# The first expert mixture's last chunk of tokens chosen and listed in two parts, with the logits' copy and the exponents' bias on ScalarE

## The chip, the cores and the metric

The kernel runs on one core of a Trainium2 chip. The metric is the device time of one launch in microseconds, the median of several executions. The engines are TensorE (PE; its weight loads are PEld), VectorE (DVE), ScalarE (ACT), GpSimd (POOL) and SyncE (SP), which here only issues transfers.

## The reference

Six layers follow each other, each with a residual and a layer norm behind it: an attention, a cross attention (x0 below), a mixture of 64 experts (moe), a linear attention, a second cross attention and a mixture of 7 experts. There are 2048 tokens of 128 numbers. The change lies at the seam of x0 and moe. What moe computes:

```python
logits = (x @ gate_w.T).astype(jnp.float32)          # 2048 x 64
probs = jax.nn.softmax(logits, axis=-1)
topk_p, topk_i = jax.lax.top_k(probs, TOP_K)         # 8 of 64 experts
topk_p = topk_p / jnp.sum(topk_p, axis=-1, keepdims=True)
flat_e = topk_i.reshape(-1)
onehot = jax.nn.one_hot(flat_e, NUM_EXPERTS, dtype=jnp.int32)
pos_all = jnp.cumsum(onehot, axis=0) - 1             # place of a token in its expert's queue
...
dispatch = dispatch.at[flat_e, pos].set(x_rep, mode='drop')   # CAPACITY = 32 per expert
g = jax.nn.silu(jnp.einsum('ech,eih->eci', dispatch, w_gate))
u = jnp.einsum('ech,eih->eci', dispatch, w_up)
y = jnp.einsum('eci,ehi->ech', g * u, w_down)
...
out = (y_tok * w[:, None]).reshape(T, TOP_K, H).sum(axis=1)
```

Only the first 32 tokens that choose an expert are used by it. The kernel therefore needs, for each expert, the list of its first 32 tokens.

## The kernel before

The 2048 tokens lie as 16 tiles of 128. x0 treats two tiles in a step and writes its loop by hand: in step e each engine does its part of several pairs of tiles, so the order on an engine is the order of the code. While x0 still runs, the choice of experts for moe begins, in four chunks of 4 tiles (G = 4, NC = 4). `next_chunks` (L349) says in which step a chunk starts: chunks 0 and 1 in step 6, chunk 2 in step 8, chunk 3 in step 10. Steps 8 to 10 are the tail of x0, in which few matmuls are left.

A chunk goes through these stations:

1. PE multiplies the turned tokens by the gate (`start_stage`, L509 to L516) into one PSUM bank.
2. DVE copies the 4 x 64 logits out of PSUM (L1129), takes the eight largest of each token (L1132), marks them (L1135), writes a key (a number that falls with the token's place) where a mark stands (L1137), and subtracts the largest logit from all (L1139). This is `choose_experts`.
3. PE turns the keys so that experts lie on partitions (`turn_keys`, L687); ACT copies them into `found8` (`keys_in`, L1555), behind the 32 best of the chunks before.
4. DVE lists the 32 best of these 288 keys in four rounds of eight (`first_tokens`, L1146 and L1149), alternating between the two buffers `found8`. Chunk 0 is listed in step 7, chunks 1 and 2 in step 9, chunk 3 in the function `moe` after x0.
5. ACT takes the exponent of the differences (`exp_logits`, L1546), DVE multiplies it with the mask of chosen experts (`expert_weights`, L1169, all four chunks at the head of `moe`).

Two halves of the batch lie on partitions 0 to 63 and 64 to 127; `first_of_both` merges their lists (PE L697, DVE L1158 and L1161), PE spreads the result (L703), DVE makes indices of it (L1258, L1260). Then POOL gathers the tokens, 16 indirect transfers (L1889) from a table `xw` in memory. A row of that table holds a token's 128 numbers and its 64 weights. SP writes the tokens' part from x (`write_rows`, L1959) and the weights' part from `wn` (`write_weights`, L1965, two transfers, one for each half), and POOL's first gather waits for the indices and for all six of these writes (`moe.rows`, L1887). The writes of the weights are issued when the last `expert_weights` is done (`moe.wn`, L1963).

PSUM has four banks called `one`, which PE takes in turn (`take`); a taker waits for the reader of four takes ago.

The rest of ACT's order in a step of x0 matters too: the exponents of the attention's scores (`probs`, L1565) for pairs 2e and 2e + 1, between them the copy of the turned tokens (`xT_out`, L1463), then the copies L1594 (`oTs`) and L1603 (`oraw`), on which PE waits for the outputs of the step.

Of the kernel before, what the change touches and what calls it, by code (L numbers as in the profile page):

```python
# [9 lines left out]
B, T, D, H = 32, 64, 128, 16  # L10
# [49 lines left out]
ROWS_WRITTEN = 6 * 16  # L60

# [58 lines left out]
def build(nc, d, out, upto=6):  # L120

    ctx = ExitStack()
    with ctx:
# [225 lines left out]
        def next_chunks(L, e):  # L349

            first = {4: (), 6: (0, 1)} if L == "x0" else {4: (0,), 6: (1,)}
            return {**first, 8: (2,), 10: (3,)}.get(e, ())
# [71 lines left out]
        def _(pe):  # L424
# [76 lines left out]
            def start_stage(L, ch):  # L501
# [7 lines left out]
                xt_wait(pe, L, ch)  # L509
# [3 lines left out]
                for i in range(G):  # L513
                    t0 = (ch * G + i) * P
                    last = mm(o[:, i * n:i * n + e], xT[:, t0:t0 + P], w, start=True, stop=True)
# [164 lines left out]
            def turn_keys(c):  # L680
# [3 lines left out]
                for i in range(G):  # L684
                    for u in range(2):
                        r = slice(T * u, T * u + T)
                        last = mm(o[r, i * T:i * T + T], rep[r, c * G + i, :], cst["ident"][r, r], start=True, stop=True,  # L687
# [3 lines left out]
            def moe():  # L691

                turn_keys(NC - 1)
                pe.wait_ge(S("moe.listed"), NC)
                o = take(pe, "one", "moe.both", "moe.best", 1)
                for u in range(2):
                    last = mm(o[0:E0, u * CAP:u * CAP + CAP], cst["ident"][:, u * E0:u * E0 + E0], found8[0][:, 0:CAP], start=True, stop=True,  # L697
# [253 lines left out]
        def _(dve):  # L951
# [77 lines left out]
            def attention(L):  # L1029
# [44 lines left out]
                for i in steps(L):  # L1074
# [29 lines left out]
                    if L == "x0" and "moe" in SEQ:  # L1104
# [4 lines left out]
                        elif e == 9:  # L1109
                            first_tokens(1)  # L1110
                            first_tokens(2)
                    if L == "x1" and e - 2 == NQ - 1:
                        dve_ln_b(dve, L, e - 2, 2)
                    for c in next_chunks(L, e):
                        start_stage(after(L), c)
# [9 lines left out]
            def choose_experts(g):  # L1125

                t = slice(g * G, g * G + G)
                dve.wait_ge(S("moe.lg_psum"), g + 1)
                v.tensor_copy(lg[:, t, :], slot_of["moe", "lg", g][:, 0:G * E0].rearrange("p (g e) -> p g e", g=G)).then_inc(S("moe.lg"), 1)  # L1129
                dve.wait_ge(S("moe.lg"), g + 1)  # L1130
                for k in range(g * G, g * G + G):
                    last = v.max(m8[:, k, :], lg[:, k, :])  # L1132
                link(last)
                for k in range(g * G, g * G + G):
                    last = v.match_replace(rep[:, k, :], m8[:, k, :], lg[:, k, :], MARK)  # L1135
                link(last)
                v.scalar_tensor_tensor(out=rep[:, t, :], in0=rep[:, t, :], scalar=MARK, in1=cst["first_key"][:, t].unsqueeze(2).to_broadcast([P, G, E0]),  # L1137
                                       op0=ALU.is_equal, op1=ALU.mult).then_inc(S("moe.sel"), 1)
# [26 lines left out]
            def expert_weights(g):  # L1165
# [913 lines left out]
```

## Time and profile before

| | us |
|---|---|
| median of 3 runs | 599.12 |
| lowest, highest | 597.77, 599.84 |
| the profiled execution | 601.13 |
| its span, first to last instruction | 599.3 |

In the profiled execution PE is busy for 79% of the span, DVE 66%, ACT 45%, POOL 43%; TensorE's granted clock has a mean of 0.906 of full speed. The chain of work that ended last is half PE and a fifth DVE. The stretch that the change touches runs from 122 us (step 6 of x0) to about 183 us (the first experts). A timeline row gives the start, the busy time, the engine, the line and operation, and in brackets how long the engine idled before it and what ended that.

### The profile page before, as it was taken

To read this page: it belongs to the slowest core of one execution; us is meant where nothing else is said; L and a number is where in the kernel's file an instruction comes from. 1 tells how busy PE (TensorE), PEld (TensorE's weight loads), DVE (VectorE), ACT (ScalarE), POOL (GpSimd) and SP (SyncE) were. 2 spreads that over 40 slices of the span, in tenths; PEclk is the share of its full clock that TensorE was granted. 3 is DMA by queue.
4 is the path that set the end of the run, shared out by engine and by line. 5 is a ranking of instruction groups with operands and counts; after the bars stand their busy time and mean duration, and the time that the engine had idled before them with its cause. 6 is when DMAs were issued, how large, how long until landed. Compare 5 with 4: busy or idle time off the path is not lost.

```text
span 599.3 us, 12924 instructions
## 1 busy us (share of the span) xinstructions
PE 474.5 (79%) x4999; PEld 312.3 (52%) x4999; DVE 393.7 (66%) x1109; ACT 272.5 (45%) x538; POOL 256.2 (43%) x312
## 2 busy tenths in 40 slices
PE   3976898994169998678888889855859999999862
PEld 1762344463149996334443344443547777666620
DVE  2577454589864785664656567656978778888712
ACT  1144556742121205745553676624714456566404
POOL 4612353133270212036349411665521477777732
PEclk9879999997569999999799999956769999999987
DMA  8991000048430002500000000100013122332141
GB/s 298 416 380 57 2 4 3 3 111 271 109 80 10 3 3 70 229 1 3 1 3 2 2 4 2 34 29 31 32 58 111 52 74 91 116 135 88 40 162 70
DMA packets 20221, 47.78 MB, mean 80 GB/s; under 512 B 5248, under 2 KB 9216, under 8 KB 19200
## 3 DMA queue, kind: packets, MB, share of 16 engines
q1 hardware_dynamic: 16576, 39.57, 19.8%
q0 software_dynamic: 3584, 7.38, 3.6%
q8 instruction: 40, 0.66, 0.5%
q14 instruction: 21, 0.17, 0.1%
HBM read 30.66 MB, written 16.14 MB: 78 GB/s over the span
## 4 chain that ended last, share of the span: by engine, by line
PE 50%; DVE 20%; ACT 12%; issue 6%; POOL 5%; DMA 5%; SPq 1%; POOLq 0%; ACTq 0%; DVEq 0%
PE big L824 10%; PE big L777 7%; ACT pool L1530 6%; PE big L573 4%; PE one L824 4%; PE one L590 3%; PE big L554 3%; POOL xd L1851 3%; DVE PT L1047 2%; PE one L491 2%; PE one L617 1%; DMA rows<-in_rows 1%; PE big L540 1%; DVE w0r L1341 1%; DVE stats L937 1%
## 5 line engine op out<-in xcount | busy, mean ns | idle before, releaser
L824 PE MATMUL big<-poolr 128*128 128x512 f32 (+1 forms) x216 | 75.4, 432 | 13.2 <-DVE poolr L1352 5.6
L1796 POOL TENSOR_SCALAR veps<-mv 128x2 f32<-128x2 f32 (+1 forms) x36 | 8.3, 232 | 171.6 <-DVE mv L940 161.2
L1861 POOL DMA_INDIRECT y<-qs,few x56 | 63.1, 1126 | 25.3 <-issue 12.8
L1040 DVE TENSOR_REDUCE mx<-big 128x16 f32<-128x1024 f32 x32 | 39.0, 1222 | 40.9 <-PE big L554 40.7
L1530 ACT ACTIVATE pool<-qs,constants 128x512 f32<-128x512 f32 x96 | 61.0, 712 | 1.5 <-DVE qs L1015 1.5
L1736 ACT ACTIVATE pool<-big 128x512 f32<-128x512 f32 (+1 forms) x54 | 32.2, 596 | 64.4 <-PE big L824 64.4
L573 PE MATMUL big<-pool 64*64 64x512 f32 x384 | 51.1, 605 | 8.3 <-ACT pool L1530 4.8
L1815 POOL TENSOR_SCALAR pool<-pool,constants 128x512 f32<-128x512 f32 x64 | 43.1, 692 | 24.8 <-PE big L554 24.2
L824 PEld LDWEIGHTS big<-poolr 128*128 128x128 f32 (+1 forms) x216 | 39.3, 194 | 26.4 <-issue 9.2
L1384 DVE TENSOR_TENSOR pool<-pool,big 128x512 f32<-128x512 f32 (+1 forms) x54 | 36.9, 683 | 22.4 <-ACT pool L1736 22.2
L1565 ACT ACTIVATE PT<-big 128x1024 f32<-128x1024 f32 x32 | 32.7, 1021 | 37.5 <-PE big L578 37.5
L1851 POOL DMA_INDIRECT xd<-rl,few x32 | 33.0, 1031 | 28.5 <-DVE rl L1226 20.1
L824 PE MATMUL big<-poolr,w0r 128*128 128x512 f32 (+1 forms) x108 | 45.0, 417 | 0.0
L1463 ACT ACTIVATE xT<-one 128x256 f32<-128x256 f32 (+1 forms) x32 | 13.7, 431 | 57.1 <-PE one L484 57.1
L824 PE MATMUL one<-poolr 128*128 128x512 f32 (+1 forms) x108 | 36.3, 418 | 0.8 <-DVE poolr L1389 0.8
L554 PE MATMUL big<-pool,qs 64*64 64x512 f32 x256 | 33.4, 594 | 0.0
L590 PE MATMUL one<-PT,vbd 128*32 128x64 f32 x1536 | 30.2, 229 | 3.9 <-DVE PT L1047 3.0
L484 PE MATMUL one<-constants,x 128*128 128x128 f32 x80 | 16.0, 300 | 19.6 <-DVE x L947 9.4
L590 PEld LDWEIGHTS one<-PT,vbd 128*32 128x32 f32 x1536 | 24.5, 115 | 11.8 <-issue 7.9
L1866 POOL TENSOR_TENSOR poolr<-pool,poolr 128x512 fp32r<-128x512 f32 x14 | 18.2, 1303 | 28.6 <-DVE poolr L1386 28.4
L1389 DVE TENSOR_TENSOR poolr<-pool,poolr 128x512 fp32r<-128x512 f32 (+1 forms) x40 | 27.8, 695 | 1.4
L1803 POOL TENSOR_SCALAR x<-s,mv,rstd 128x128 f32<-128x128 f32 x32 | 25.3, 800 | 1.7
(268 smaller groups left out, 1070.6 us busy)
## 6 DMA issues: line engine op xcount, KB each, us to landing
xd<-rl SPq DMA_DIRECT2D x1, 7540.0 KB, 35.9
w<-in_w_gu SPq DMA_DIRECT2D x1, 4416.0 KB, 20.3
PT<-xd SPq DMA_DIRECT2D x14, 260.0 KB, 3.6
pool<-in_w_down SPq DMA_DIRECT2D x2, 1536.0 KB, 9.3
w<-in_w_gu SPq DMA_DIRECT2D x1, 2816.0 KB, 9.9
vbd<-in_w_gu SPq DMA_DIRECT2D x7, 352.0 KB, 3.2
vbd<-y SPq DMA_DIRECT2D x4, 512.0 KB, 6.1
vbd<-in_w_gu SPq DMA_DIRECT2D x1, 1728.0 KB, 11.8
```

Of the source, the lines that this page charges most:

```text
L554: last = mm(o[part(u), bank(half)], qs[part(half), ch % 2, c:c + T], kx[L][ch % 2][part(half), :, c:c + T], start=L != "x0", stop=True, sk ...
L573: last = mm(o[part(u), bank(half)], k, qx[L][ch % 2][part(half), :, c:c + T], start=L != "x0", stop=lin, skip_group_check=True)
L590: last = mm(o[32 * j:32 * j + VW, col:col + T], vbd[:, r // G % 2, r % G, h, :], PT[:, r % 2, h, :], start=True, stop=True, skip_group_che ...
L777: last = mm(o[:, i * P:i * P + P], sT(b, j)[:, i * P:i * P + P], yp[:, n, c, :], start=i == 0 and n == 0 and c == 0, stop=n == 15 and c == ...
L824: last = mm(o, weights[a_], data[b_], start=start and i == 0, stop=stop and i == len(PASSES) - 1)
L1040: v.tensor_reduce(mx[:, r % 2, :], slot_of[L, "m", r][:].rearrange("p (h k) -> p h k", h=H), X, ALU.max)\
L1384: v.tensor_tensor(h_full[c][0:k], sil[j % 2][0:k, :], slot_of["ffn.gu", j][0:k, 512:1024], ALU.mult).then_inc(S("ffn.gu_read"), 1)
L1530: last = a(qx[L][ch % 2][:, m, :], qs[:, ch % 2, :], ACT.Copy, scale=cst["head_of"][:, m:m + 1])
L1565: a(PT[:, p % 2].rearrange("p h t -> p (h t)"), slot_of[L, "e", p][:], ACT.Exp, scale=float(DK) ** -0.5)\
L1815: last = g_.tensor_scalar(kx[L][ch % 2][:, m, :], kT[:, ch * CW:ch * CW + CW], cst["head_of"][:, m:m + 1], 1.0, ALU.mult, ALU.mult)
L1851: g_.indirect_dma_start(out=xd, out_offset=bass.IndirectOffsetOnAxis(ap=slot[:, r, n:n + 1], axis=0), in_=stage[:, i, r, :], in_offset=Non ...
L1861: g_.indirect_dma_start(out=y2, out_offset=bass.IndirectOffsetOnAxis(ap=dest[:, k, i:i + 1], axis=0), in_=yb[k % 2][:, i, :], in_offset=No ...
```

## The change

The last chunk of 4 tiles becomes two of 2 tiles, so there are five parts (`PARTS`). Part 3 (tiles 12 and 13) is multiplied by the gate in step 9 and chosen on DVE between the lists of chunks 1 and 2; part 4 (tiles 14 and 15) is chosen in step 10. Each of the two is turned, copied to `found8` and listed on its own, over 32 + 128 = 160 keys. ACT now copies the logits out of PSUM (`logits_out`), and the subtraction on DVE is gone: ACT negates the largest logits of the tiles and gives them as a bias to one exponent for each tile. In `moe`, DVE multiplies three chunks' weights ahead of the last two lists and the two small parts behind them; ACT takes the two small parts' exponents behind both copies of keys. SP waits for five parts of weights.

```diff
+PARTS = [(0, G), (G, G), (2 * G, G), (3 * G, G // 2), (3 * G + G // 2, G // 2)]
+NPART = len(PARTS)
         def next_chunks(L, e):
-            first = {4: (), 6: (0, 1)} if L == "x0" else {4: (0,), 6: (1,)}
-            return {**first, 8: (2,), 10: (3,)}.get(e, ())
+            if L == "x0":
+                return {6: (0, 1), 8: (2,), 9: (3,), 10: (4,)}.get(e, ())
+            return {4: (0,), 6: (1,), 8: (2,), 10: (3,)}.get(e, ())
...
-                xt_wait(pe, L, ch)
+                first, count = PARTS[ch] if L == "moe" else (ch * G, G)
+                pe.wait_ge(S("ln.xT_ready"), LN0[before(L)] + (first + count) // 2)
...
             def moe():
-                turn_keys(NC - 1)
-                pe.wait_ge(S("moe.listed"), NC)
+                turn_keys(NPART - 2)
+                turn_keys(NPART - 1)
+                pe.wait_ge(S("moe.listed"), NPART)
...
                             first_tokens(1)
+                            choose_experts(3)
                             first_tokens(2)
...
-            def choose_experts(g):
-                t = slice(g * G, g * G + G)
-                dve.wait_ge(S("moe.lg_psum"), g + 1)
-                v.tensor_copy(lg[:, t, :], slot_of["moe", "lg", g][:, 0:G * E0].rearrange("p (g e) -> p g e", g=G)).then_inc(S("moe.lg"), 1)
-                dve.wait_ge(S("moe.lg"), g + 1)
-                for k in range(g * G, g * G + G):
+            def choose_experts(c):
+                first, count = PARTS[c]
+                t = slice(first, first + count)
+                dve.wait_ge(S("moe.lg"), c + 1)
+                for k in range(first, first + count):
                     last = v.max(m8[:, k, :], lg[:, k, :])
...
-                v.tensor_tensor(ex0[:, t, :], lg[:, t, :], m8[:, t, 0:1].to_broadcast([P, G, E0]), ALU.subtract).then_inc(S("moe.less"), 1)
             def first_tokens(c):
-                old, new = found8[c % 2], found8[(c + 1) % 2]
+                n = CAP + PARTS[c][1] * T
+                old, new = found8[c % 2][:, 0:n], found8[(c + 1) % 2]
...
             def moe():
-                for g in range(NC):
-                    expert_weights(g)
-                first_tokens(NC - 1)
+                for c in range(NPART - 2):
+                    expert_weights(c)
+                first_tokens(NPART - 2)
+                first_tokens(NPART - 1)
+                for c in range(NPART - 2, NPART):
+                    expert_weights(c)
                 first_of_both()
...
-            def exp_logits(ch):
-                t = slice(ch * G, ch * G + G)
-                act.wait_ge(S("moe.less"), ch + 1)
-                a(ex0[:, t], ex0[:, t], ACT.Exp).then_inc(S("moe.exp"), 1)
+            def logits_out(c):
+                t = slice(PARTS[c][0], sum(PARTS[c]))
+                if c == 0:
+                    act.wait_ge(S("attn.e_psum"), pairs_done("x0", 11))
+                act.wait_ge(S("moe.lg_psum"), c + 1)
+                a(lg[:, t].rearrange("p n e -> p (n e)"), slot_of["moe", "lg", c][:, 0:PARTS[c][1] * E0], ACT.Copy).then_inc(S("moe.lg"), 1)
+            def exp_logits(c):
+                t = slice(PARTS[c][0], sum(PARTS[c]))
+                act.wait_ge(S("moe.sel"), c + 1)
+                link(a(negm[:, t], m8[:, t, 0], ACT.Copy, scale=-1.0))
+                for k in range(PARTS[c][0], sum(PARTS[c])):
+                    last = a(ex0[:, k], lg[:, k], ACT.Exp, bias=negm[:, k:k + 1])
+                last.then_inc(S("moe.exp"), 1)
...
                     if not lin and now:
                         probs(2 * e + 1)
+                    if L == "x0" and "moe" in SEQ:
+                        for c in next_chunks(L, e):
+                            logits_out(c)
...
             def moe():
-                exp_logits(NC - 1)
-                keys_in(NC - 1)
+                for c in range(NPART - 2, NPART):
+                    keys_in(c)
+                for c in range(NPART - 2, NPART):
+                    exp_logits(c)
...
                 def write_weights(c0, c1):
-                    sp.wait_ge(S("moe.wn"), c1)
+                    sp.wait_ge(S("moe.wn"), NPART)
```

On ACT, in step 6 of x0, the order before is this (`xT` is the turned tokens, `PT` the exponents of scores, `oTs` and `oraw` the copies for the attention's output):

```order
L1463 ACTIVATE xT<-one 128x256 [waits ln_xT_psum]
L1565 ACTIVATE PT<-big 128x1024 [waits attn_pv_done,attn_e_psum]
L1594 ACTIVATE oTs<-one 128x256 [waits attn_y_psum,attn_t2_psum]
L1603 ACTIVATE oraw<-one 128x512 [waits attn_t4_psum,attn_pv_done]
L1565 ACTIVATE PT<-big 128x1024 [waits attn_pv_done,attn_e_psum]
L1555 ACTIVATE rl<-one 128x256 [waits prefill,moe_kT_psum]
```

Behind it, the two copies of logits (the rows `pool<-one`) stand between the step's second exponent and the copy `oTs`:

```order
L1473 ACTIVATE xT<-one 128x256 [waits ln_xT_psum]
L1587 ACTIVATE PT<-big 128x1024 [waits attn_pv_done,attn_e_psum]
L1558 ACTIVATE pool<-one 128x256 [waits moe_lg_psum,attn_e_psum]
L1558 ACTIVATE pool<-one 128x256 [waits moe_lg_psum]
L1619 ACTIVATE oTs<-one 128x256 [waits attn_y_psum,attn_t2_psum]
L1628 ACTIVATE oraw<-one 128x512 [waits attn_t4_psum,attn_pv_done]
L1587 ACTIVATE PT<-big 128x1024 [waits attn_pv_done,attn_e_psum]
```

Both copies come behind an exponent that does not need them, and DVE's first choice now waits for `moe_lg` from there.

On DVE, at the head of `moe`, before (the first row is the four weights, then the last list, then the first row of the merge):

```order
L1169 SCALAR_TENSOR_TENSOR pool<-pool 128x256 [waits moe_exp] x4
L1146 MAX rl<-rl 128x8 [waits moe_keys]
L1149 MATCH_REPLACE rl<-rl 128x288 [waits dve_chain]
L1146 MAX rl<-rl 128x8 [waits dve_chain]
L1149 MATCH_REPLACE rl<-rl 128x288 [waits dve_chain]
L1146 MAX rl<-rl 128x8 [waits dve_chain]
L1149 MATCH_REPLACE rl<-rl 128x288 [waits dve_chain]
L1146 MAX rl<-rl 128x8 [waits dve_chain]
L1158 MAX rl<-one 64x8 [waits moe_both_psum,moe_listed]
```

In the changed kernel three weights stand ahead of part 3's list; from that list's last row on:

```order
L1153 MAX rl<-rl 128x8 [waits dve_chain]
L1153 MAX rl<-rl 128x8 [waits moe_keys,moe_listed]
L1156 MATCH_REPLACE rl<-rl 128x160 [waits dve_chain]
L1153 MAX rl<-rl 128x8 [waits dve_chain]
L1156 MATCH_REPLACE rl<-rl 128x160 [waits dve_chain]
L1153 MAX rl<-rl 128x8 [waits dve_chain]
L1156 MATCH_REPLACE rl<-rl 128x160 [waits dve_chain]
L1153 MAX rl<-rl 128x8 [waits dve_chain]
L1176 SCALAR_TENSOR_TENSOR pool<-pool 128x128 [waits moe_exp,moe_listed]
L1176 SCALAR_TENSOR_TENSOR pool<-pool 128x128 [waits moe_exp]
L1165 MAX rl<-one 64x8 [waits moe_both_psum]
```

The last two multiplications of weights moved from ahead of the last list to behind it, and with them the moment at which SP may issue the write of the weights.

## Rows read from the trace of the kernel before

**Rows 1.** Chain that ended last, in order of time: start us, us, what.
```profile
156.12 0.65 PE one L697 x4
164.04 2.62 DMA pool<-xw,few
```

**Rows 2.** Timeline, step 6 of x0: start us, us, engine, line, operation, idle before.
```profile
123.59 0.61 DVE L1132 MAX8 few<-pool 128x8 f32<-128x64 f32 x4
...
125.39 1.02 ACT L1565 ACTIVATE PT<-big 128x1024 f32<-128x1024 f32 x1 [2.77 <-PE big L578]
125.48 0.42 DVE L1139 TENSOR_TENSOR pool<-pool,few 128x256 f32<-128x256 f32 x1
...
126.31 0.38 ACT L1594 ACTIVATE oTs<-one 128x256 f32<-128x256 f32 x1
```

**Rows 3.** Timeline, steps 7 and 8: first list to the third choice.
```profile
130.25 0.36 DVE L1055 RECIPROCAL rden<-one 128x32 f32<-128x32 f32 x1 [0.54 <-PE one L599]
...
131.15 0.46 DVE L1146 MAX8 rl<-rl 128x8 f32<-128x288 f32 x1
...
134.19 0.41 ACT L1546 ACTIVATE pool<-pool 128x256 f32<-128x256 f32 x1
...
136.16 1.10 PE L515 MATMUL one<-weights,xT 128*128 128x64 f32 x8 [0.47 <-ACT xT L1463]
...
137.31 0.42 DVE L1129 COPY pool<-one 128x256 f32<-128x256 f32 x1 [0.58 <-PE one L515]
...
137.76 0.61 DVE L1132 MAX8 few<-pool 128x8 f32<-128x64 f32 x4
```

**Rows 4.** Timeline of DVE, from step 9 to the indices.
```profile
139.99 0.42 DVE L934 TENSOR_TENSOR s<-one,x 128x256 f32<-128x256 f32 x1
...
141.13 0.43 DVE L1146 MAX8 rl<-rl 128x8 f32<-128x288 f32 x1
...
151.08 1.42 DVE L1169 SCALAR_TENSOR_TENSOR pool<-pool 128x256 f32<-128x256 f32 x4
...
152.46 0.46 DVE L1146 MAX8 rl<-rl 128x8 f32<-128x288 f32 x1
...
155.61 0.46 DVE L1146 MAX8 rl<-rl 128x8 f32<-128x288 f32 x1
...
159.43 0.17 DVE L1260 TENSOR_SCALAR few<-few 128x16 uint32<-128x16 f32 x1
```

**Rows 5.** DVE by form, 122 to 160 us: count, busy us, mean ns, idle.
```profile
L1146 DVE MAX8 rl<-rl 128x8 f32<-128x288 f32 x16 | 7.3, 459 | 0.5
L1149 DVE MATCH_REPLACE8 rl<-rl 128x288 f32<-128x288 f32 x12 | 5.3, 443 | 0.0
...
L1132 DVE MAX8 few<-pool 128x8 f32<-128x64 f32 x16 | 2.4, 214 | 0.1
```

**Rows 6.** Timeline: the write of the weights, and the first gather.
```profile
152.53 1.29 SPq L1965 DMA_DIRECT2D xw<-pool  x2
...
159.91 1.31 POOL L1889 DMA_INDIRECT pool<-xw,few  x1 [15.88 <-DVE few L1260]
```

**Rows 7.** Line L1965 alone, from issue to landing.
```profile
DMA to landing us min/median/max: 3.8/4.2/4.5
```

**Rows 8.** DMA issues, a store of equal size: KB each, us to landing.
```profile
out_x<-x SPq DMA_DIRECT2D x4, 256.0 KB, 2.1
```

**Rows 9.** Windows: length, then PE, PEld, DVE, ACT, POOL busy, granted clock.
```profile
167.00:175.00 8.00, 7.16 (x82) 4.72 (x85) 5.10 (x24) 1.30 (x4) 6.17 (x7) 0.50 0.32 86
```

**Rows 10.** Chain in order of time, matmuls of the experts: start us, us.
```profile
167.46 2.76 PE one L736 x32
...
180.14 3.96 PE big L777 x48
...
185.56 2.79 PE big L777 x48
...
199.96 1.44 PE one L736 x32
```

More of the change, by code:

```diff
@@ L508, in start_stage @@
                     return
-                xt_wait(pe, L, ch)
+                first, count = PARTS[ch] if L == "moe" else (ch * G, G)
+                pe.wait_ge(S("ln.xT_ready"), LN0[before(L)] + (first + count) // 2)
                 w, n, e = (gateT, E0, E0) if L == "moe" else (wrT, 8, R1)
                 o = take(pe, "one", (L, "lg", ch), f"{L}.lg", ch + 1)
-                for i in range(G):
-                    t0 = (ch * G + i) * P
+                for i in range(count):
+                    t0 = (first + i) * P
                     last = mm(o[:, i * n:i * n + e], xT[:, t0:t0 + P], w, start=True, stop=True)
@@ L683, in turn_keys @@
                 o = take(pe, "one", ("moe.kT", c), "moe.keys", c + 1)
-                for i in range(G):
+                first, count = PARTS[c]
+                for i in range(count):
                     for u in range(2):
                         r = slice(T * u, T * u + T)
-                        last = mm(o[r, i * T:i * T + T], rep[r, c * G + i, :], cst["ident"][r, r], start=True, stop=True,
+                        last = mm(o[r, i * T:i * T + T], rep[r, first + i, :], cst["ident"][r, r], start=True, stop=True,
                                   skip_group_check=True)
@@ L691, in moe @@
             def moe():
-                turn_keys(NC - 1)
-                pe.wait_ge(S("moe.listed"), NC)
+                turn_keys(NPART - 2)
+                turn_keys(NPART - 1)
+                pe.wait_ge(S("moe.listed"), NPART)
                 o = take(pe, "one", "moe.both", "moe.best", 1)
                 for u in range(2):
-                    last = mm(o[0:E0, u * CAP:u * CAP + CAP], cst["ident"][:, u * E0:u * E0 + E0], found8[0][:, 0:CAP], start=True, stop=True,
+                    last = mm(o[0:E0, u * CAP:u * CAP + CAP], cst["ident"][:, u * E0:u * E0 + E0], found8[NPART % 2][:, 0:CAP], start=True, stop=True,
                               skip_group_check=True)
@@ L1114, in attention @@
                     for c in next_chunks(L, e):
-                        start_stage(after(L), c)
+                        if not (L == "x0" and c == 3):
+                            start_stage(after(L), c)
                     if lin and e in (2, 4):
@@ L1123, in attention @@
                         x_low(0)
[L1125 to L1131 removed]
+            def choose_experts(c):
+                first, count = PARTS[c]
+                t = slice(first, first + count)
+                dve.wait_ge(S("moe.lg"), c + 1)
+                for k in range(first, first + count):
                     last = v.max(m8[:, k, :], lg[:, k, :])
                 link(last)
[L1134 removed]
+                for k in range(first, first + count):
                     last = v.match_replace(rep[:, k, :], m8[:, k, :], lg[:, k, :], MARK)
                 link(last)
[L1137 removed]
+                v.scalar_tensor_tensor(out=rep[:, t, :], in0=rep[:, t, :], scalar=MARK, in1=cst["first_key"][:, t].unsqueeze(2).to_broadcast([P, count, E0]),
                                        op0=ALU.is_equal, op1=ALU.mult).then_inc(S("moe.sel"), 1)
[L1139 removed]
             def first_tokens(c):
[L1143 removed]
+                n = CAP + PARTS[c][1] * T
+                old, new = found8[c % 2][:, 0:n], found8[(c + 1) % 2]
                 dve.wait_ge(S("moe.keys"), c + 1)
@@ L1554, in keys_in @@
                     act.wait_ge(S("prefill"), 16)
-                a(found8[c % 2][:, CAP:], slot_of["moe.kT", c][:, 0:HCW], ACT.Copy).then_inc(S("moe.keys"), 1)
+                n = PARTS[c][1] * T
+                a(found8[c % 2][:, CAP:CAP + n], slot_of["moe.kT", c][:, 0:n], ACT.Copy).then_inc(S("moe.keys"), 1)
             def attention(L):
```

6 lines of the change are left out of this document (3 added, 3 removed).

## The prediction

> **What bounds the kernel now.** I read the chain that ended last first, in order of time, and looked where it passes through the lines of the change. From the logits of chunk 2 on (137.31) it is DVE without a break, up to the merge on PE at 156.12; then POOL's gathers, whose landing releases PE, a stretch of 2.62 us [rows 1], and PE's matmuls of the experts. What delays the first gather therefore delays all behind it. In the timeline of DVE the reader should see that its instructions stand end to end from the first choice at 123.59 [rows 2] to the last list's end, 155.61 + 0.46 = 156.07 [rows 4], with only two waits: 0.54 us for PE before a normalisation and 0.58 us for the logits of chunk 2 [rows 3]. The seam is bound by DVE's work, its sum, and by when it can begin. Then I looked at what else the first gather waits for. It starts at 159.91, released by DVE's indices [rows 6], which end at 159.43 + 0.17 = 159.60 [rows 4]. The other condition, the write of the weights, is issued at 152.53 [rows 6] and takes 3.8 to 4.5 us to land [rows 7], so it is there by 157.03 and has about 2.6 us to spare.
>
> **What DVE is spared and what it gets.** The copy of logits costs 137.76 - 137.31 = 0.45 us [rows 3]. A choice without it and without the subtraction takes 125.48 - 123.59 = 1.89 [rows 2]. From the third choice to the next instruction it is 139.99 - 137.76 = 2.23 [rows 3, 4], so a subtraction is 0.34. Four copies and four subtractions: 3.2 us less on DVE.
>
> Against this stand two more pieces. A list over 288 keys takes 156.07 - 152.46 = 3.61 us [rows 4]: four maxima of 0.459, three replacements of 0.443, and 0.44 of gaps [rows 5]. For 160 keys no row exists. The same maximum over 64 columns takes 0.214 [rows 5]; on the line between, 160 columns take 0.319, 70% of the long one, and I take the replacement in proportion, 0.31. A short list is then 4 x 0.319 + 3 x 0.31 + 0.44 = 2.65, two are 5.3 in place of 3.61, so 1.7 more. The bounds are the 64-column price (1.9 a list, 0.3 more in all) and the full price (3.6 more); the line stands between measured ends, so I take it. A half choice lies between half of 1.89 and all of it; four maxima take 0.61 where one takes 0.21 [rows 2, 5], so most of it is per tile, and I take 1.1, two of them 0.3 more than one whole. The weights cost 152.46 - 151.08 = 1.38 for four [rows 4]; three stay ahead of the lists, 1.04, and the two small ones go behind, where DVE waits for PE's merge anyway.
>
> Net, DVE's work up to the last list falls by 3.2 + 0.34 - 1.7 - 0.3 = 1.5 us.
>
> **The start that is lost.** DVE's first choice now waits for ACT's copy, and on ACT that copy stands behind the step's second exponent of scores, which ACT itself cannot begin before 125.39, since it waits for PE, and which lasts 1.02 us [rows 2]. The next instruction there starts at 126.31, and a copy of 128x256 out of PSUM takes 0.38 [rows 2], so the first choice begins at about 126.73 in place of 123.59: 3.1 us late. Part of it is absorbed. Two choices (3.78), a layer norm (141.13 - 139.99 = 1.14 [rows 4]) and a normalisation (131.15 - 130.25 = 0.9 [rows 3]) bring the first list to 132.55, 1.4 late; the wait of 0.54 and two subtractions and a copy have gone. List (3.65 with its wait), layer norm, normalisation (0.7): DVE is ready for chunk 2 at 138.05. Its logits come from PE, where L515 starts at 136.16 and takes 1.10 [rows 3]. PE is late there too: the copies push `oTs`, on which it waits, back by up to 0.76, and DVE's normalised outputs, on which it waits next, come 1.4 later, partly behind matmuls that it has anyway. I take 0.45, between 0 and 1.4; with 0.38 for ACT's copy the logits are there at 138.1. The choice starts at 138.14 (before 137.76) and, without the subtraction, ends at 140.03 (before 139.99). From there: layer norm 1.14, list 3.62, half choice 1.1, list 3.65, half choice 1.1, three weights 1.04, two short lists 5.32. The last list ends at 157.0, 0.95 later than 156.07. In short, the gain in work (1.5) and the two waits (about 0.7 of which go) pay for 2.2 of the 3.1.
>
> ACT's new work (a negation and four exponents of 64 columns in place of one exponent of 0.41 [rows 3], for each chunk) has no row of its own size. An exponent of 64 columns costs between a quarter of 0.41 and 0.41. At 0.25 the five take 1.2 us, which ends about when the copy of the turned tokens is due, and costs nothing; at 0.41 they take 2.05 and the logits of chunk 2 come 0.85 later. The keys of part 4 are ready long before their list, since part 3's list stands between. The two more PSUM banks that PE takes shift the turn of the banks; a taker waits as before for the reader of four takes ago, which is a copy done by then, so I cost it at nothing; were one late, PE would show a new wait on a `one` bank.
>
> **The write that becomes late.** SP waits for all five parts of weights. The last two multiplications now follow the last list, so they end at 157.0 + 0.5 = 157.5, in place of 151.08 + 1.42 = 152.50 [rows 4]. The write is the same two transfers. Before, the first was issued at 152.53 and the later landing lay at about 152.53 + 4.5 = 157.03 [rows 6, 7], 4.53 after the weights. So the rows are complete at 162.0. The indices come at 157.0 + (159.60 - 156.07) = 160.5. POOL starts 159.91 - 159.60 = 0.3 after its last release, so at 162.3, by the write, where it would be 160.85 by the indices. Against 159.91 this is 2.4 us more: 0.95 from DVE, 1.45 from the write. Nothing behind the gathers gives it back: the next piece of the chain is the landing of a gather [rows 1], and all 16 start later by the same. The order on POOL and SP is unchanged; SP has nothing else queued behind this write until the next layer.
>
> The profiled execution of 601.13 (span 599.3) would become 603.5. It lies 2.0 above the median of the runs; the shift is a sum of durations and does not scale, so on the median: 599.12 + 2.4 = **601.5**.
>
> **The rivals.**
>
> A. The write lands early and stays hidden. It has 2048 rows of 256 bytes, but nothing else is queued then, and a store of the same 256 KB lands in 2.1 us [rows 8]. With 2.1 and 0.65 for the second issue the rows are there at 160.3, before the indices, and only DVE's 0.95 is left: 600.1. Against it: the store has far longer rows, and both transfers of this write took 3.8 us or more [rows 7]. The Trainium skill, page "DMA: Bandwidth & Descriptors", section "Anatomy of one DMA — SWDGE (gpsimd) path", prices a transfer at about 2.0 us and its bytes at 436 GB/s; an estimate by it is 2.6 us for 256 KB, and the time would be some 600.3. For this transfer the trace does not agree, with 3.8 to 4.5 [rows 7].
>
> B. ACT or PE is later than I took: the five instructions on ACT at 0.41 each, or PE late by the whole 1.4. The logits of chunk 2, and with them all that follows, come 0.85 to 0.95 later: 602.4. For it: ACT's small instructions are not in the trace, and a price that is mostly fixed would be near 0.41. Against it: DVE's maxima fall to half their time from 288 to 64 columns [rows 5], and PE has matmuls to do meanwhile.
>
> C. Not slower: TensorE's clock. From 167 to 175 us it was granted 0.50, the level of 1.2 GHz, while PE was busy for 7.16 of 8 us [rows 9]. The same 32 matmuls took 2.76 us there and 1.44 later, 48 others 3.96 and 2.79 [rows 10]. If the extra pieces of gate and keys on PE, or the later start, had the higher level granted from the first gather's landing on, 1.32 + 1.17 = 2.5 would come back: 599.0. It decides at whether PE's idle stretch before the merge still lowers the clock; as two short lists stand in it instead of one, it does not get shorter, and I give this little.
>
> D. The split does what it says, but brings nothing: part 3 is listed while part 4's logits are still due. Here DVE has no gap for it to fill, as the lists of chunks 1 and 2 already fill the time in which the last logits are made; that is in the sum.
>
> **How the numbers follow.** Chances: forecast 0.64, A 0.17, B 0.12, C 0.07. The range takes in A (600.1) with cheap lists (0.6 less), and B (602.4) with lists or half choices dearer by some tenths and the runs' own scatter of about 1: 599.4 to 603.1. A change under 0.3%, 1.8 us, can't be told from none here. Of the forecast's chance some 0.12 falls under that bound, as the sum lies only 0.6 above it. Slower: 0.52 + 0.12 = 0.64. Within: 0.12 + 0.17 + 0.03 = 0.32. Faster: 0.04, from C, if more matmuls than the two groups gain.
>
> **What would show it.** In the profile after: the first of the 128x64 maxima on DVE after the second exponent of step 6, near 126.7; no wait of DVE for logits over 0.2 us later; short lists of about 2.65 us; the last list ending near 157.0; SP's write issued near 157.5; the first gather near 162.3, released by a DMA and not by DVE. A is right if that gather is released by DVE. The forecast is wrong if the last list ends before 156, or if the half clock of the experts' first matmuls is gone.

## The result, and the profile after

The changed kernel takes 603.53 us (median; 602.81 to 604.97), the kernel before 599.75 (597.77 to 602.49) in the same comparison: a ratio of 1.0071, 95% interval 1.0049 to 1.0093, which is 2.9 to 5.6 us. A ratio here is not the quotient of the two medians; where the two differ, the ratio and its interval decide. The direction was forecast; the size, 2.4 us, was not: 603.53 lies above the forecast's 601.5 and above the top of its range, 603.1. Of that difference of 2.0 us, 0.6 is the base, as the kernel before has 599.75 in this comparison and the forecast started from 599.12. The profiled execution spans 601.7 us at a granted clock of 0.914, the one before 599.3 at 0.906.

The two executions are shifted against each other before the change begins: the second exponent of scores of step 6 starts at 124.93 after and at 125.39 before [rows 2]. The change doesn't move that exponent, so from here on times are **counted from it** where two kernels are compared.

The chain that ended last in the changed kernel, in order of time (start, length, what), passes through the write, as forecast:

```profile
156.78 0.51 DVE pool L1176 x2
157.30 0.57 SPq L1992
157.91 4.24 DMA xw<-pool
162.19 0.83 issue
163.02 3.53 POOL pool L1916
166.85 0.95 POOL pool L1916
...
169.36 2.60 DMA pool<-xw,few
172.10 0.66 PE one L721 x2
172.75 2.76 PE one L742 x32
```

Against [rows 6] the first gather starts 38.09 after the exponent instead of 34.52, 3.6 us later; and it lasts 3.53 us instead of 1.31. So it ends 5.8 us later, and the experts' matmuls start 5.75 later (172.75 - 124.93 = 47.82 against 167.46 - 125.39 = 42.07 [rows 10]). ScalarE and DVE in the changed kernel (start, length, line, operation, idle time before it):

```profile
124.93 1.02 ACT L1587 ACTIVATE PT<-big 128x1024 f32<-128x1024 f32 x1 [2.77 <-PE big L582]
125.85 0.66 ACT L1558 ACTIVATE pool<-one 128x256 f32<-128x256 f32 x2
```

```profile
126.33 0.61 DVE L1139 MAX8 few<-pool 128x8 f32<-128x64 f32 x4 [4.32 <-ACT pool L1558]
...
137.84 0.61 DVE L1139 MAX8 few<-pool 128x8 f32<-128x64 f32 x4 [0.17 <-ACT pool L1558]
...
144.48 0.35 DVE L1139 MAX8 few<-pool 128x8 f32<-128x64 f32 x2
...
145.59 0.45 DVE L1153 MAX8 rl<-rl 128x8 f32<-128x288 f32 x1
...
151.35 0.32 DVE L1153 MAX8 rl<-rl 128x8 f32<-128x160 f32 x1
...
156.41 0.33 DVE L1153 MAX8 rl<-rl 128x8 f32<-128x160 f32 x1
...
160.12 2.18 DVE L1280 TENSOR_SCALAR s<-PT,few 128x512 bf16<-128x512 f16 x8
162.22 2.18 DVE L1280 TENSOR_SCALAR xT<-PT,few 128x512 bf16<-128x512 f16 x8
164.32 1.13 DVE L1280 TENSOR_SCALAR PT<-PT,few 128x512 bf16<-128x512 f16 x4
```

The last three rows are what the prediction left out: 20 comparisons of indices (they make the masks that carry the experts' results back to the tokens), which DVE runs end to end as soon as it has the indices. The first gather lies across them from 163.02 on, and ends at 166.55, 1.10 us after the last one (164.32 + 1.13 = 165.45). In the kernel before they begin 0.40 us ahead of the first gather, which starts at 159.91 [rows 6]:

```profile
159.51 2.34 DVE L1270 TENSOR_SCALAR s<-PT,few 128x512 bf16<-128x512 f16 x8
```

### The profile page after: what moved, and what is told of

It reads as the page before. It is cut to its first block, busy times and chain, and to the rows that moved or that the text cites. A ratio compares the mean times of both kernels' runs of the same rounds, so it can differ in the third digit from the quotient of the medians.

```text
span 601.7 us, 12956 instructions
## 1 busy us (share of the span) xinstructions
PE 470.6 (78%) x4999; PEld 307.8 (51%) x4999; DVE 392.4 (65%) x1113; ACT 276.9 (46%) x561; POOL 257.5 (43%) x312
## 4 chain that ended last, share of the span: by engine, by line
PE 48%; DVE 21%; ACT 12%; issue 7%; POOL 5%; DMA 5%; SPq 1%; POOLq 0%; ACTq 0%; DVEq 0%
PE big L830 10%; PE big L783 7%; ACT pool L1540 6%; PE big L577 4%; PE one L830 4%; PE big L558 3%; PE one L594 3%; POOL xd L1878 3%; DVE PT L1053 2%; PE one L494 2%; DMA rows<-in_rows 2%; DVE rl L1153 1%; DVE stats L943 1%; DVE w0r L1351 1%; PE one L869 1%
## 5 line engine op out<-in xcount | busy, mean ns | idle before, releaser
L830 PE MATMUL big<-poolr 128*128 128x512 f32 (+1 forms) x216 | 73.1, 421 | 14.5 <-DVE poolr L1362 5.5
L830 PEld LDWEIGHTS big<-poolr 128*128 128x128 f32 (+1 forms) x216 | 37.9, 188 | 27.5 <-issue 9.2
L558 PE MATMUL big<-pool,qs 64*64 64x512 f32 x256 | 34.7, 615 | 0.0
L1916 POOL DMA_INDIRECT pool<-xw,few x16 | 17.7, 1108 | 23.8 <-DMA xw<-pool 19.3
```

Source lines behind the costliest of these rows:

```text
L558: last = mm(o[part(u), bank(half)], qs[part(half), ch % 2, c:c + T], kx[L][ch % 2][part(half), :, c:c + T], start=L != "x0", stop=True, sk ...
L830: last = mm(o, weights[a_], data[b_], start=start and i == 0, stop=stop and i == len(PASSES) - 1)
```

## The experiments

Three theories were put up for the first gather. **Cover**: DVE's comparisons hold a gather up that arrives after them. **First gather**: a gather that a DMA has released is slow by itself. **Landing**: the write is usable later than the prediction took. The table has every kernel's landmarks, counted from the second exponent of step 6, worked out from the timelines; "late" is the gather's start behind the first comparison (in e2_spots_wait the comparisons begin after it).

```
                     last list  write   first       gather   late   gather  gather
                     ends       issued  comparison  starts          lasts   ends
before               30.68      27.14   34.12       34.52    0.40   1.31    35.83
changed              31.81      32.37   35.19       38.09    2.90   3.53    41.62
e1_weights_early     32.20      29.64   35.65       36.05    0.40   1.31    37.36
e2_spots_wait        31.83      32.38   42.32       38.11    -      1.23    39.34
e3_write_late        30.69      31.18   34.07       36.91    2.84   3.60    40.51
e4_copies_first      31.26      31.81   34.63       37.56    2.93   3.50    41.06
e5_gather_mid        32.22      29.66   35.68       38.77    3.09   3.34    42.11
e6_spots_by_rows     31.80      32.35   37.35       38.13    0.78   1.23    39.36
e7_one_list          30.17      28.78   33.63       34.52    0.89   4.57    39.09
e8_after             31.83      32.38   35.21       38.14    2.93   3.50    41.64
e9_last_as_before    29.85      26.30   33.30       33.69    0.39   1.31    35.00
e10_split_mended     31.65      29.09   35.10       35.49    0.39   1.31    36.80
e11_one_list_wait    30.18      28.79   33.74       34.52    0.78   1.23    35.75
```

**What is the late write worth?** The last weights are put between the two short lists:

```diff
                 first_tokens(NPART - 2)
-                first_tokens(NPART - 1)
                 for c in range(NPART - 2, NPART):
                     expert_weights(c)
+                first_tokens(NPART - 1)
```

> The changed kernel, with the weights of parts 3 and 4 between the two short lists instead of behind them. SP's write of the weights should then be issued near 154.7 us (157.30 in the changed kernel) and be complete near 159.2, ahead of the indices at 160.2 to 160.5. All three theories below say that the first gather then starts within 0.5 us of the indices and lasts about 1.3 us, as before the change; so this run sizes what the late write costs in all. By the prediction's own term that is 1.45 us (time near 602), by what the trace of the changed kernel shows at the first gather (1.2 us later than the landing and 2.2 us longer) it is 4 to 5 us (600.0 to 600.8, what is left being DVE's late start). If the time stays near 603.5 the write is not the cause at all.

Measured: 598.19 us against 598.65, a ratio of 1.0008 (0.9972 to 1.0044). The write is hidden, DVE's indices release the gather again, and it lasts 1.31 us:

```profile
159.50 1.31 POOL L1916 DMA_INDIRECT pool<-xw,few  x1 [17.22 <-DVE few L1270]
```

The gather ends 4.3 us earlier than in the changed kernel, of the 5.8 that it had lost, and the time can't be told from that before the change. So nearly all of the loss hangs on the place of two small multiplications.

**The same from the other side**: the kernel before, with only the last chunk's weights behind its last list.

```diff
-                for g in range(NC):
+                for g in range(NC - 1):
                     expert_weights(g)
                 first_tokens(NC - 1)
+                expert_weights(NC - 1)
```

> The kernel before, with the weights of the last chunk behind the last list; nothing else of the change. The write is issued near 156.4 instead of 152.53 and complete near 160.9, against indices near 159.3. By the prediction's term (start 0.3 us after the landing) the first gather starts near 161.2, 1.3 us late, time 600.4. Cover theory: the comparisons have begun 1.5 us before and run to about 165.3; the gather ends about 1 us behind them, near 166.3 instead of 161.2, and the experts' first matmuls are 4 to 5 us late; time 603 to 604.5. First-gather theory: it starts 1.2 us after the landing, near 162.1, and lasts 3.5 us; some 4.5 us late, much the same time.

Measured: 604.78 us, 1.0123 (1.0071 to 1.0176). No split and no work on ScalarE is in it, the last list ends where it did (30.69), and yet the gather ends 4.7 us later:

```profile
161.60 3.60 POOL L1890 DMA_INDIRECT pool<-xw,few  x1 [18.27 <-DMA xw<-pool]
```

The time is a little above the 603 to 604.5 that both theories gave. The gather's end lies 1.10 us after the last comparison, as the cover theory had it. Its start lies between the 161.2 of the prediction's term and the 162.1 of the first-gather theory, though the write was issued 0.5 us earlier than expected; the length is that of the changed kernel. Start and length have to be told apart.

**Start and length.** In the changed kernel the comparisons are made to wait until two gathers have landed, so that none runs beside the first:

```diff
                 dve.wait_ge(S("ld_iota"), LOADS["iota"])
+                dve.wait_ge(S("moe.xg_first"), 32)
                 spots(0, 1, 2, 3, 4)
```

> The changed kernel, with DVE's 128x512 comparisons made to wait until the first two gathers have landed. The write stays as late as in the changed kernel. Cover theory (DVE's comparisons, back to back from 160.12 to 165.45, hold the gather up): the first gather starts within 0.5 us of the last packets of the write, near 162.0, and lasts about 1.3 us, the second about 1.3. First-gather theory (a gather that follows a wait for a DMA is slow by itself, whatever DVE does): it starts near 163.0 and lasts about 3.5 us, as in the changed kernel. Landing theory (the write is complete later than its packets show): it starts near 163.0 or later and lasts 1.3 us. The time is not decisive, since the comparisons come 5 to 6 us later and other work waits for them.

```profile
163.54 1.23 POOL L1917 DMA_INDIRECT pool<-xw,few  x1 [19.27 <-DMA xw<-pool]
```

The length falls from 3.53 to 1.23 with the DMA as releaser: the comparisons make the length, and the first-gather theory falls. The start stays at 38.11, against 38.09, so the cover theory was wrong on that half: from the write's issue to the gather's start it is 163.54 - 157.81 = 5.73 us without comparisons, and 5.72 in the changed kernel with them. The landing theory holds for the start, where the prediction had taken 4.8. As a whole the kernel is slower (605.37, 1.0137, 1.0066 to 1.0208), since the comparisons are now 7 us later, DVE copies the gathered tokens only behind them, and the experts' first matmuls wait for those copies: they start 174.36 - 125.43 = 48.93 after the exponent, against 47.82 in the changed kernel.

**Is it the DMA that released it, or the moment of arrival?** To the first experiment, whose write is hidden, a wait of POOL for the eighth comparison is added, so that a semaphore of DVE releases the gather in the midst of the run:

```diff
                     pl.wait_ge(S("moe.rows"), ROWS_WRITTEN)
+                    pl.wait_ge(S("moe.sT"), 2)
```

> The first experiment (early weights, write hidden), with POOL's first gather made to wait for DVE's eighth 128x512 comparison. The gather is then released by DVE, not by a DMA, some 2 us after the comparisons began, near 161.4 us. Cover theory (a gather that arrives while the comparisons run back to back gets through only when they are done): it ends about 1.1 us after the last comparison, near 165.5, and so lasts about 4 us. Rival (only a gather that a DMA has released is long): it lasts about 1.3 us, as in the first experiment.

DVE's last comparisons and POOL's gather:

```profile
166.55 1.14 DVE L1280 TENSOR_SCALAR PT<-PT,few 128x512 bf16<-128x512 f16 x4
```

```profile
165.44 3.34 POOL L1917 DMA_INDIRECT pool<-xw,few  x1 [19.95 <-DVE s L1280]
```

It ends at 168.78, 1.09 after the last comparison. It lasts less than the 4 us expected, as POOL starts only 0.83 us after the eighth comparison. This kernel was run once (604.63 us), which says nothing of its time. For the gather's length the releaser does not matter, the moment does. In the opposite experiment the write stays late, and the comparisons wait for the same completion as the gather:

```diff
                 dve.wait_ge(S("ld_iota"), LOADS["iota"])
+                dve.wait_ge(S("moe.rows"), ROWS_WRITTEN)
                 spots(0, 1, 2, 3, 4)
```

> The changed kernel, with DVE's comparisons made to wait for the same completion of the write as POOL's first gather; the write stays late. Both start near 163.0. Cover theory, with the gather arriving no later than 0.5 us after the first comparison, as before the change: the gather lasts about 1.3 us instead of 3.53 and ends 2.2 us earlier than in the changed kernel; the time falls by about 2 us against it. Rival (a gather that a DMA has released is long beside comparisons wherever it arrives): it ends 1.1 us after the comparisons, near 169.4, and the time rises by about 3 us.

```profile
162.00 2.35 DVE L1280 TENSOR_SCALAR s<-PT,few 128x512 bf16<-128x512 f16 x8 [2.08 <-DMA xw<-pool]
```

```profile
162.78 1.23 POOL L1917 DMA_INDIRECT pool<-xw,few  x1 [19.29 <-DMA xw<-pool]
```

Released together, the gather lasts 1.23 us, with a comparison under way when it starts. The kernel takes 600.91 us, 1.0045 (1.0014 to 1.0075); the changed kernel itself, unaltered beside it:

> The changed kernel itself, unaltered, beside the others on the same chip: the ratio of 1.007 should come again, and the first gather should again start 5.7 us after the write's issue and end 1.1 us after the last of the first 20 comparisons.

604.84 us, 1.0111 (1.0064 to 1.0157): the loss comes again, with the gather 5.76 after the issue and its end 1.10 after the last comparison. One wait more on DVE, which delays it by 2.1 us, takes 2.3 us off the gather's end. The two ratios lie 3.9 us apart where 2 were expected, but their intervals meet.

**How much of the start is lost?** ScalarE's first two copies are put ahead of the second exponent of step 6, where ScalarE waits for PE anyway:

```diff
+                    if L == "x0" and "moe" in SEQ and e == 6:
+                        for c in next_chunks(L, e):
+                            logits_out(c)
                     if not lin and now:
                         probs(2 * e + 1)
-                    if L == "x0" and "moe" in SEQ:
+                    if L == "x0" and "moe" in SEQ and e != 6:
```

> The changed kernel, with ScalarE's copies of the first two chunks' logits ahead of the second exponent of step 6 instead of behind it. DVE's first choice then starts near 123.8 instead of 126.33. If DVE's start decides, as the prediction has it (2.2 of 3.1 us absorbed), the last short list ends about 1 us earlier, and with it write, indices, comparisons and gather: 602.5. If DVE's seam is bound by the logits of chunk 2 from PE, the last list moves by less than 0.3 us and the time stays at 603.5.

Measured: 601.01 us, 1.0076 (1.0041 to 1.0112). The first choice starts 3.2 us earlier, the last list ends 0.55 earlier (31.26 against 31.81), between the two expectations. The time was expected at 602.5 or 603.5; the ratio of 1.0076 can't be told from that of the changed kernel (1.0071, and 1.0111 when it was repeated). Most of the start went into a new wait:

```profile
122.67 0.61 DVE L1139 MAX8 few<-pool 128x8 f32<-128x64 f32 x4 [1.15 <-ACT pool L1558]
...
136.78 0.61 DVE L1139 MAX8 few<-pool 128x8 f32<-128x64 f32 x4 [0.99 <-ACT pool L1558]
```

The second row is chunk 2's choice, which waits 0.99 us for logits that PE and ScalarE make, and starts 0.57 us earlier than in the changed kernel (12.34 after the exponent, against 12.91), as the last list ends 0.55 earlier. Up to there DVE's work is not the bound; behind it, it is.

**The split left out, and a cliff.** One last list as before, its weights multiplied inside it (after the second maximum), copies and exponents on ScalarE with the first copies ahead:

```diff
-PARTS = [(0, G), (G, G), (2 * G, G), (3 * G, G // 2), (3 * G + G // 2, G // 2)]
+PARTS = [(g * G, G) for g in range(NC)]
...
+                    if i == 8 and between is not None:
+                        between()
...
+                first_tokens(NPART - 1, lambda: expert_weights(NPART - 1))
```

> The changed kernel without the split: the last chunk is chosen and listed in one piece, its weights multiplied inside that list after the second of its four maxima, and the first two copies of logits stand ahead of the second exponent of step 6. What is left of the change is the copying and the biased exponents on ScalarE. If the loss of the changed kernel came from the place of the last weights and from the start, and what ScalarE takes over is a gain on DVE, the last list ends 0.5 to 1 us earlier than before the change (counted from the second exponent of step 6), the write is hidden, and the time is 0.5 to 1 us below before: a ratio of 0.998 to 0.999. If DVE's seam is bound by the logits of chunk 2 and not by its work, less than 0.5 us.

The last list ends at 30.17 instead of 30.68, as the theory has it, but the time is 601.78 us, 1.0054 (1.0024 to 1.0084). The write was issued at 28.78 and came a little too late: the gather starts 5.74 us after that issue, as in the runs whose row names the DMA, though its row here names DVE's indices (they end 0.79 us before it; before the change it was 0.29).

```profile
160.05 2.19 DVE L1276 TENSOR_SCALAR s<-PT,few 128x512 bf16<-128x512 f16 x8
...
164.25 1.14 DVE L1276 TENSOR_SCALAR PT<-PT,few 128x512 bf16<-128x512 f16 x4
```

```profile
160.94 4.57 POOL L1913 DMA_INDIRECT pool<-xw,few  x1 [16.27 <-DVE few L1266]
```

The gather starts 0.89 us after the first comparison and lasts 4.57, to 0.12 after the last. The test of it is the same kernel with the comparisons waiting for the write too:

> The kernel with one list and the weights inside it, in which the write was complete some 0.15 us after the comparisons had begun and the first gather lasted 4.57 us. Here the comparisons wait for the write's completion too, which makes them 0.1 to 0.3 us later. Cover theory, with the order of arrival deciding: the gather starts at the same place and lasts 1.2 to 1.3 us, and the experts' first matmuls come 3.2 us earlier; ratio to before about 0.999 to 1.001 in place of 1.0054. Rival (something else in that kernel makes the gather long): 4.5 us and 1.005 again.

```profile
161.37 2.35 DVE L1276 TENSOR_SCALAR s<-PT,few 128x512 bf16<-128x512 f16 x8
```

```profile
162.15 1.23 POOL L1914 DMA_INDIRECT pool<-xw,few  x1 [16.26 <-DVE few L1266]
```

The comparisons start 0.11 us later, the gather at the same 34.52, and it lasts 1.23 instead of 4.57: 598.16 us, 0.9971 (0.9941 to 1.0000). A wait of a tenth of a microsecond on DVE gives 3.3 us at the gather. The ratio is better than the 0.999 to 1.001 expected; its interval reaches into them. Whether the 0.11 us decide, or that DVE has waited for the same event, is not separated: the two runs in which the gather starts 0.78 late are the two with that wait.

**Two versions without the cliff.** In the first, the last chunk is treated as before the change (subtraction on DVE, one exponent on ScalarE ahead of the keys, all four weights ahead of the one last list); the rest is as in the kernel with one list.

```diff
+                if c == NPART - 1:
+                    v.tensor_tensor(ex0[:, t, :], lg[:, t, :], m8[:, t, 0:1].to_broadcast([P, count, E0]), ALU.subtract).then_inc(S("moe.less"), 1)
...
-                for c in range(NPART - 1):
+                for c in range(NPART):
                     expert_weights(c)
```

> The kernel with one last list, and the last chunk treated on DVE and ScalarE as before the change (subtraction on DVE, one exponent ahead of the keys, all four weights ahead of the last list); its logits, and all of the first three chunks, as in the changed kernel with the first copies ahead of the second exponent. The write is issued ahead of the last list, so its completion, 5.0 us later, lies before the indices and the first gather lasts about 1.3 us. Last list, indices and first gather should end 0.7 to 0.8 us earlier than before the change (a copy and a subtraction less on DVE behind chunk 2's logits). Ratio to before 0.998 to 0.9995, within what can be told from no change. If it is above 1.002, the copies on ScalarE cost something that has not been seen.

Measured: 597.60 us against 599.81, 0.9972 (0.9942 to 1.0001). The gather starts at 33.69, 0.83 earlier than before the change (0.7 to 0.8 expected); the time cannot be told from no change with certainty. In the second, the split is kept and both mends are made (the diffs of e1_weights_early and e4_copies_first together):

> The changed kernel with both mends: the last two weights between the two short lists and the first copies ahead of the second exponent. The write is hidden, so what is left against before is DVE's last list, 0.4 to 0.6 us later (0.57 of the start got back, 0.55 of weights now ahead of the last list's end), and with it the gathers: ratio 1.000 to 1.002.

Measured: 598.95 us, 0.9982 (0.9955 to 1.0009), but the gather starts at 35.49, 0.97 later than before the change and 0.4 to 0.6 more than expected. Between these two kernels, which differ in the split and in the last chunk's treatment, the gather starts 1.8 us apart, in a difference of the times that is inside both intervals. The split and the place of the last weights alone, e7_one_list against e10_split_mended, make 31.65 - 30.17 = 1.48 us at the last list's end.

## Why the prediction was wrong

**DVE's work: right.** A whole choice takes 1.89 us, a half one 145.59 - 144.48 = 1.11 (1.1 was taken), two short lists 156.41 + 0.33 - 151.35 = 5.39 (5.32). ScalarE's four biased exponents and the negation took 1.06 + 0.20 = 1.26 (1.2).

**The start that is lost: right in kind and nearly in size.** The first choice starts 1.40 after the exponent (1.34 forecast), and the last list ends at 31.81 (31.61 forecast; 30.68 before). What was lost at the end is 1.13 us instead of 0.95. That it was absorbed by the wait for chunk 2's logits is what the experiment with the copies first shows.

**The write that becomes late: the mechanism was right, the term mis-sized.** It was put at 1.45 us. The issue came at 32.37, 0.26 later than forecast. From the issue to the gather's start it takes 5.72 us, not 4.8: the later landing counts from the second issue (4.24 from 157.91 on), and POOL then needs 0.83 us more, where I had taken the 0.3 that it needed after DVE's indices. By these the gather starts at 38.09 instead of 36.91.

**The step that failed** is one that was not written out: that the gather, once started, lasts 1.31 us as in [rows 6]. That row was read as a property of the gather. It holds where the gather starts at most 0.78 us after DVE's first comparison, as far as these runs show. Moved 2.9 us behind their start, it takes 3.53, and 2.22 us come on top. With the two corrections (1.18 and 2.22) the forecast of 38.22 for the gather's end becomes the measured 41.62. In the kernel before, the same write moved alone costs 4.7 us at the gather.

The Trainium skill bears on this place: page "SBUF — State Buffer", section "Who interferes with whom", says that a `tensor_scalar` on DVE can, in some of its modes, take the port pair which GpSimd needs to write the descriptors of its DMAs, that the one issued first has it for the whole instruction and the other fully blocks. The runs agree that such work on DVE can hold a gather up, and that the order decides: 1.31 us or less where the gather came at most 0.78 us after the first comparison, 3.34 to 4.57 where it came 0.89 or more after it. They differ in how long: not one comparison (2.18 us for eight) held it up, but all that were left. The same page of the Trainium skill, section "A bandwidth-pool intuition that's wrong (but worth ruling out)", has a DMA blocked until some 115 ns after DVE's end: the gather ended 0.12 us after it in one run here, and 1.09 to 1.10 in the five others that were held up. That a port is the means was not shown; no run changed the comparisons' type or operands.

**"Nothing behind the gathers gives it back": not so in this execution.** The shift is 5.75 us at the experts' first matmuls and 601.7 - 599.3 + 0.46 = 2.9 at the end. The same two instructions of ScalarE, before:

```profile
291.72 0.69 ACT L1601 ACTIVATE oraw<-one,constants 128x512 f32<-128x512 f32 x1 [1.51 <-PE one L590]
...
305.04 0.39 ACT L1463 ACTIVATE xT<-one 128x256 f32<-128x256 f32 x1 [1.75 <-PE one L484]
```

and after:

```profile
296.97 0.69 ACT L1626 ACTIVATE oraw<-one,constants 128x512 f32<-128x512 f32 x1 [1.51 <-PE one L594]
...
309.17 0.38 ACT L1473 ACTIVATE xT<-one 128x256 f32<-128x256 f32 x1 [1.75 <-PE one L487]
```

The shift is 296.97 - 291.72 + 0.46 = 5.71 at the first and 4.59 at the second. The stretch between them, in windows (length; PE, PEld, DVE, ACT and POOL busy; granted clock), before and after:

```profile
290.00:295.00 5.00, 5.00 (x85) 4.28 (x78) 0.41 (x2) 3.34 (x6) 0.73 (x2) 0.50 0.01 3
295.00:300.00 5.00, 4.53 (x26) 1.50 (x25) 4.09 (x10) 1.51 (x3) 2.31 (x4) 0.97 0.00 0
```

```profile
290.00:295.00 5.00, 2.69 (x23) 1.10 (x22) 4.43 (x11) 3.43 (x7) 2.25 (x4) 0.89 0.01 2
295.00:300.00 5.00, 4.85 (x87) 3.56 (x86) 1.57 (x3) 3.42 (x6) 0.97 (x2) 0.77 0.01 3
```

Before, 85 matmuls ran at the level of 1.2 GHz; after, the same stretch comes later and part of it has 2.4 GHz. Worked out in the same way, 1.0 us more comes back up to 449 us and 0.7 up to 582. In this comparison the kernel as a whole loses 3.8 us by the medians where the gather's end loses 5.8: that the time came nearer to the forecast than the gather did is luck. When the changed kernel was repeated (e8_after), the ratio made 6.6 us.

The clock can take as well as give back. Averaged over its runs, the granted clock is 0.914 for the kernel before; it is 0.914 to 0.916 for the four versions whose first gather is short and starts at most 1.6 us later than before the change (e1_weights_early, e9_last_as_before, e10_split_mended, e11_one_list_wait), and 0.906 to 0.913 for the changed kernel, in both of its series, and the other five that were run more than once. In e3_write_late (0.906) the ratio makes 7.4 us where the gather loses 4.7. What lowers the clock there was not tested.

**The rivals.** A (the write stays hidden) did not happen, but the time of 600.1 that it gave is near that of e1_weights_early, 1.0008. The later part of the write landed 4.24 us after its own issue, where A had 2.1. B (ScalarE or PE later) did not: chunk 2's choice waits 0.17 us, and the five instructions on ScalarE took 1.26 us, not 2.05. C, the clock, was not had by the change: the experts' first 32 matmuls took 2.76 us, as before [rows 10], at the level of 1.2 GHz. For what follows them it differs between executions of one kernel. A later group of 32, in the changed kernel, in e1_weights_early and in the changed kernel repeated (e8_after):

```profile
178.25 1.91 PE one L765 x32
```

```profile
171.96 1.05 PE one L765 x32
```

```profile
178.38 1.09 PE one L765 x32
```

The granted clock was 0.50 at the first and 1.00 at the other two.

D was right: the split brings DVE nothing, and costs its two short lists (5.39 us in place of 3.61).

## What to carry to other kernels

Before you push a transfer's start back, look at what the neighbouring engines run at its new time, not only at what it waits for; a duration read in one place holds for that company alone. Count a transfer's cover up to the start of the instruction that waits for it: the write had 2.6 us to spare by its landing, but only 159.91 - (152.53 + 5.72) = 1.7 by the gather's start. Where its late end falls into a run of other work, letting that work wait for the same event may be faster than letting it go ahead: here it shortened the gather in both kernels in which it was tried, and in one of them the gain in time is clear of both intervals (1.0054 to 0.9971).

## What was not expected of the hardware

A gather issued by POOL lasts 1.23 to 1.31 us when it starts at most 0.78 us after the first of 20 back-to-back comparisons on DVE, and 3.3 to 4.6 us when it starts 0.89 us or more after it; later gathers get through beside the same comparisons at 0.95 us each, while DVE slows (eight comparisons take 2.35 us in e6_spots_by_rows, 2.18 in the changed kernel). Why a gather loses against the whole run of comparisons, not one of them, stays open. From the issue of two writes of 2048 rows of 256 bytes in all to POOL's next instruction it took 5.72 to 5.78 us in the six profiles in which POOL waited for it alone. POOL starts 0.29 us after DVE's indices where these alone are awaited, and 0.83 after the landing of the write; but the landing does not make the difference, since in e5_gather_mid it also needs 0.83 after a comparison of DVE. The indices are the first that POOL waits for in the code, the write and that comparison come behind; whether this order matters was not tested, and the cause stays open.
